# Quantised self-attention: one further product, its result unread, behind six of the eight weighings of a turn

## The chip, the cores and the metric

The kernel runs on one core of a Trainium2 chip. The metric is the time of one execution on the device in microseconds (us). The core has a matrix engine (TensorE, PE in the profile, its weight loads PEld), VectorE (DVE), ScalarE (ACT), GpSimd (POOL) and a queue that issues transfers (SP). TensorE's clock stands at one of two levels, 2.4 or 1.2 GHz; the profile gives the granted share of full speed, 1.00 or 0.50.

## What is computed

A decoder of two layers over x of 64 sequences x 64 positions x 256 features. Layer 0 is self-attention, cross-attention and a gated MLP, each with a residual and a layer norm. Layer 1 is a quantised self-attention, a grouped cross-attention and a product in fp8, again with residual and norm. The change lies in the quantised self-attention:

```python
WQ = _quant_weight(q_weight).T            # int4 weights, also WK, WV, WO
result, ch_bias, n = _chunk_decompose(hidden_states.reshape(bsz * tgt, H))   # int4 rows by chunks of 32
def proj(w_orig, w_dq_t, b):
    y = result @ w_dq_t + ch_bias @ w_orig.astype(jnp.float32).T
    return y.reshape(-1, H)[:n] + b
attn = jnp.einsum('bqhd,bkhd->bhqk', Q, K)          # 32 heads of 8 features
probs = jax.nn.softmax(attn, axis=-1)
ctx = jnp.einsum('bhqk,bkhd->bqhd', probs, V).reshape(bsz * tgt, H)
r2, cb2, n2 = _chunk_decompose(ctx)
out = (r2 @ WO + cb2 @ o_weight.astype(jnp.float32).T).reshape(-1, H)[:n2] + o_bias
```

## The kernel before

Six blocks follow each other, one for each sublayer; between two of them all engines meet. The quantised self-attention is the fourth, `quantised_attention_block`. Its 4096 rows are worked in 16 turns of 256 rows (four sequences). `four_deep` lays four turns over each other: in each pass of the loop an engine works on `new` (range of the chunks of x, its quantisation), `mid` (projections, scores, softmax, weighing), `old` (quantisation of the attended rows) and `oldest` (output projection, residual, norm). The order of the work on each engine is written out by hand in its `turn`; waits between engines are on semaphores.

A turn has eight units, u = 0 to 7, of 512 columns of scores each. TensorE's part for a unit is `scores` (L2276, products of 32 rows x 64 columns with 256 moving columns), `turn_probs` (L2288, four transposes of 128 columns) and `weigh` (L2305). `weigh(i, u)` makes eight small products: the turned probabilities of 64 rows stand still, and 18 columns of v (16 of values, 2 that sum the probabilities) move past them. They fill columns 0 to 287 of the bank `bO`; columns 288 to 511 are used by nothing. Its last product raises `weighed[u]`. For that signal wait: `take_pT` on ScalarE, which may then overwrite the buffer that the weighing has read four units before, and `take_att` on VectorE, which waits for unit 2 and unit 7, divides by the sums and leaves the attended rows.

The other work of TensorE in a turn is dense where it projects and thin elsewhere: `project_k` (L2225), `project_q` (L2235), `project_out` and `project_v` (L2243, L2245) move 256 columns past 128 x 128 weights; `spread_x` (L2197, L2208) moves 8 columns past 128 x 128 weights, `turn_cmax` (L2192) and `spread_att` (L2197) are small too. Each f32 product stands in the records as two instructions, a transpose as one. In the order of TensorE's `turn` (L2309 on), the weighings of units 4 and 7 frame the first two projections, and the rest of the turn after the projections reads: turn_probs 0, turn_att, weigh 0, turn_probs 1, scores, turn_probs 2, turn_cmax, weigh 1, turn_probs 3, spread_x, weigh 3, turn_probs 4, weigh 2, turn_cmax, turn_probs 5, spread_att, turn_probs 6, weigh 5, weigh 6, turn_probs 7, and then weigh 4 of the next pass ahead of project_k. VectorE's `restore` (L2433) makes the rows that project_k needs.

Of the kernel before, what the change touches and what calls it, by code (L numbers as in the profile page):

```python
# [1572 lines left out]
def this(i):  # L1573

    return nth(i.n, 1, 1)


def last(i):

    return nth(i.n, 1, 0)  # L1580
# [472 lines left out]
def quantised_attention_block(nc, sh):  # L2053
# [10 lines left out]
    PAIRS = 16  # L2064
    VW = 2 * W + 2
    M = ChunkQuantiser.M
    Q, K, V, O = range(4)
    with ExitStack() as ctx:
        looped = []

        def sb(name, shape, dt=F32):
            return ctx.enter_context(nc.sbuf_tensor("d_" + name, shape, dt))
# [13 lines left out]
        w = sb("w", [128, 4, C, D])  # L2086
# [18 lines left out]
        bS, bP, bO, bX = sh.bank[0:4], sh.bank[4], sh.bank[5], sh.bank[6:8]  # L2105
# [44 lines left out]
        def _(pe):  # L2150
            pe.wait_ge(w_step, 6)
            for n in range(4):
                for o in range(C):
                    for c in range(C):
                        op = pe.transpose(bS[n][:, c * 256 + o * 128:c * 256 + (o + 1) * 128], w_int[:, n, o, c * 128:(c + 1) * 128], sh.ident[:, :])
# [135 lines left out]
            def weigh(i, u):  # L2291
                if i is None:
                    return
                r, n = u // 4, u % 4
                pe.wait_ge(pT_taken[u], this(i))
                if r == 0:
                    pe.wait_ge(v_taken, this(i))
                    pe.wait_ge(att_ready[1], last(i))
                else:
                    pe.wait_ge(att_ready[0], this(i))  # L2300
                for c in range(C):
                    for p in range(2):
                        j = 8 * c + 2 * n + p
                        for b in range(2):
                            op = pe.matmul(bO[b * S:(b + 1) * S, j * VW:(j + 1) * VW], pT[:, u % 4, 2 * c + p, b * S:(b + 1) * S],  # L2305
                                           v[:, i.k, 2 * r + b, j, :], start=True, stop=True)
                op.then_inc(weighed[u], 1)

            def turn(new, mid, old, oldest):  # L2309
                weigh(old, 4)  # L2310
                project_k(mid, oldest)
                project_q(mid)
                weigh(old, 7)
                project_out(oldest, mid)
                scores(mid, 0, 0, 5, True)
# [4 lines left out]
                turn_probs(mid, 0, 7, True)  # L2320
                turn_att(old, mid)
                weigh(mid, 0)
                turn_probs(mid, 1, 0, False)
                scores(mid, 1, 1, 2, False)
# [449 lines left out]
```

## Time and profile before

| | |
|---|---|
| median of three runs | 3158.14 us (3135.93, 3158.14, 3161.92) |
| the profiled execution | 3147.52 us, its span 3145.4 us |
| mean granted clock of TensorE | 0.930 |
| TensorE busy over the span | 2807.8 us (89%) |
| weight loads | 2429.2 us (77%) |
| VectorE, ScalarE, GpSimd | 63%, 42%, 41% |

The span is the time from the first to the last instruction. Slices of the page are a fortieth of it (78.6 us); the quantised self-attention lies in slices 27 to 35. Busy time of a matrix product includes the time in which it runs down, so that products overlap in the records: the pace of a series is read from one start to the next. Start and duration of merged rows of the timeline belong to the whole group.

### The profile page before, as it was taken

The page shows a single profiled execution, that of the slowest core. Times are in us where ns is not written, and L with a number is a line of the kernel's source. Part 1 is how long each engine was busy: PE and PEld are TensorE (multiplying, and loading weights), DVE is VectorE, ACT ScalarE, POOL GpSimd, SP SyncE. Part 2 cuts the span into 40 slices and gives each one's busy share as a digit, 9 for nine tenths or more (in the row PEclk, how much of TensorE's full clock was granted, in tenths as well). Part 3 has the DMA queues.
Part 4 walks back from the last instruction along what each step waited for, and adds up shares of the span by engine and source line. Part 5 has one row for each costly group of instructions (what it writes and reads, how often), then busy time and mean ns, then how long its engine had stood idle before and what let it go on. Part 6 is the DMA issues. An engine that isn't in the chain of part 4 may idle for free. (4 is left out here: it accounts for less than half of the span.)

```text
span 3145.4 us, 62447 instructions
## 1 busy us (share of the span) xinstructions
PE 2807.8 (89%) x22416; PEld 2429.2 (77%) x22416; DVE 1988.1 (63%) x4026; ACT 1320.8 (42%) x3154; POOL 1278.0 (41%) x1605
## 2 busy tenths in 40 slices
PE   6999999995899999999999699967999999599994
PEld 6999999994788888888888688855777777477773
DVE  5555555554788888888888544434667665366666
ACT  2222222223666666666566422212333322166666
POOL 3111111112576766667676211112454444234444
PEclk9999999997999999999999899986889877699996
DMA  3000000002000000000000100010000000010001
GB/s 132 7 7 7 3 7 7 7 0 91 6 3 5 3 5 3 5 4 4 5 3 3 41 0 0 0 32 11 8 7 10 7 7 4 23 35 27 27 11 58
DMA packets 42646, 49.08 MB, mean 16 GB/s; under 512 B 4176, under 2 KB 33744, under 8 KB 42064
## 3 DMA queue, kind: packets, MB, share of 16 engines
q1 hardware_dynamic: 42576, 48.16, 4.6%
q8 instruction: 43, 0.70, 0.1%
q14 instruction: 27, 0.22, 0.0%
HBM read 35.57 MB, written 4.19 MB: 13 GB/s over the span
## 5 line engine op out<-in xcount | busy, mean ns | idle before, releaser
L1077 POOL TENSOR_TENSOR b_rows<-b_rows,b_swapped 128x512 f32<-128x512 f32 x160 | 204.1, 1284 | 133.4 <-DVE b_swapped L864 133.4
L1018 ACT ACTIVATE b_probs<-bank,b_shift,b_q_scale 128x128 f32<-128x128 f32 x512 | 227.8, 458 | 71.1 <-DVE b_shift L895 71.0
L504 POOL TENSOR_TENSOR a_probs<-a_probs,a_rs 128x512 f32<-128x512 f32 x64 | 66.8, 1044 | 324.3 <-DVE a_rs L403 317.1
L46 PE MATMUL bank<-a_xT,a_wq 128*128 128x256 f32 x512 | 153.8, 300 | 39.8 <-DVE a_xT L370 39.8
L1124 POOL TENSOR_TENSOR b_probs<-b_probs,b_rs 128x512 f32<-128x512 f32 x128 | 133.2, 1040 | 111.3 <-DVE b_rs L915 108.0
L2577 ACT ACTIVATE d_probs<-d_probs 128x512 f32<-128x512 f32 x128 | 78.5, 629 | 229.0 <-DVE d_probs L2474 229.0
L1087 POOL TENSOR_TENSOR b_rms<-b_rms,sh_minus_half 128x8 f32<-128x8 f32 (+1 forms) x128 | 169.6, 1325 | 10.6
L872 DVE TENSOR_REDUCE b_ss<-b_squares 128x4 f32<-128x512 f32 x192 | 125.2, 680 | 61.0 <-ACT b_squares L993 61.0
L46 PE MATMUL bank<-b_wo,b_oT 128*128 128x256 f32 x512 | 150.7, 294 | 1.4 <-DVE b_oT L838 1.4
L47 PE MATMUL bank<-a_xT,a_wq 128*128 128x256 f32 x512 | 148.7, 290 | 0.0
L48 PE MATMUL bank<-a_xT,a_wq 128*128 128x256 f32 x512 | 148.3, 290 | 0.0
L46 PE MATMUL bank<-a_wo,a_oT 128*128 128x256 f32 x512 | 147.5, 288 | 0.0
L124 POOL TENSOR_SCALAR sh_rstd<-sh_meanvar 128x2 f32<-128x2 f32 (+1 forms) x80 | 17.7, 221 | 319.4 <-DVE sh_meanvar L116 264.0
L48 PE MATMUL bank<-b_wo,b_oT 128*128 128x256 f32 x512 | 145.5, 284 | 0.0
L47 PE MATMUL bank<-b_wo,b_oT 128*128 128x256 f32 x512 | 144.8, 283 | 0.0
L47 PE MATMUL bank<-a_wo,a_oT 128*128 128x256 f32 x512 | 143.8, 281 | 0.0
L48 PE MATMUL bank<-a_wo,a_oT 128*128 128x256 f32 x512 | 143.8, 281 | 0.0
L1285 DVE TENSOR_TENSOR c_h<-c_silu,bank 128x512 f32<-128x512 f32 x64 | 44.0, 688 | 147.0 <-PE bank L48 146.0
L378 DVE TENSOR_TENSOR a_qT<-bank,a_cos 128x256 f32<-128x256 f32 x256 | 95.8, 419 | 64.5 <-PE bank L48 64.5
L465 ACT COPY a_pT<-bank 128x512 f32<-128x512 f32 x64 | 37.5, 586 | 234.5 <-PE bank L289 234.5
L729 PE MATMUL bank<-b_kT,b_qT 128*128 128x128 f32 x1024 | 135.2, 275 | 0.0
L2584 ACT COPY d_pT<-bank 128x512 f32<-128x512 f32 x128 | 74.9, 585 | 142.2 <-PE bank L2288 141.8
(347 smaller groups left out, 9432.6 us busy)
## 6 DMA issues: line engine op xcount, KB each, us to landing
a_xT_in<-in_xT SPq DMA_DIRECT2D x16, 256.0 KB, 2.5
sh_x<-in_x SPq DMA_DIRECT2D x1, 4096.0 KB, 25.0
b_ctx_in<-in_ctxT SPq DMA_DIRECT2D x32, 128.0 KB, 2.0
d_x_in<-sh_x SPq DMA_DIRECT2D x16, 256.0 KB, 2.3
e_x_in<-sh_x SPq DMA_DIRECT2D x16, 256.0 KB, 2.3
e_cT<-in_ctxT SPq DMA_DIRECT2D x32, 128.0 KB, 2.5
out<-sh_x SPq DMA_DIRECT2D x16, 256.0 KB, 2.1
a_qT<-in_L_attn_Wq SPq DMA_DIRECT2D x1, 2048.0 KB, 8.5
```

The lines of the kernel that those rows point to most:

```text
L46: pe.matmul(out, left[0], right[0], start=start, stop=False)
L47: pe.matmul(out, left[0], right[1], start=False, stop=False)
L48: return pe.matmul(out, left[1], right[0], start=False, stop=stop)
L378: last = dve.tensor_tensor(qT[:, g, :, 2 * u + hh, :], bA[u][:, hh * T2:(hh + 1) * T2].rearrange("p (b q) -> p b q", b=NB), cos_b, ALU.mult)
L729: op = pe.matmul(bS[:, o:o + 128], qT[:, g, b, 2 * p:2 * p + 2, :].rearrange("p h q -> p (h q)"), kT[:, g, b].rearrange("p a k -> p (a k)" ...
L872: dve.tensor_reduce(ss[:, unit, :], squares[:, unit % 2, :].rearrange("p (h e) -> p h e", h=R), AX.X, ALU.add).then_inc(summed[unit], 1)
L1018: op = act.activation(probs[:, g % 2, keys], bS[:, keys], ACT.Exp, bias=shift[:, g % 2, a:a + 1], scale=q_scale[:, g, a // 2, a % 2:a % 2 ...
L1077: pool.tensor_tensor(rows[:, unit, :], rows[:, unit, :], swapped[:, half, :], ALU.add).then_inc(added[unit], 1)
L1087: pool.tensor_tensor(ms, ms, sh.minus_half[:, 0:n], ALU.pow).then_inc(rms_ready[step], 1)
L1124: pool.tensor_tensor(pr, pr, rs[:, g % 2, :].unsqueeze(2).to_broadcast([128, R, 128]), ALU.mult).then_inc(probs_ready[g], 1)
L2577: act.activation(probs[:, u, :], probs[:, u, :], ACT.Exp, scale=SCALE).then_inc(exp_ready[u], 1)
L2584: act.copy(pT[:, u % 4, :, :], bP[:, :].rearrange("p (j n) -> p j n", j=4)).then_inc(pT_taken[u], 1)
```

## The change

Behind the eight products of `weigh`, for u % 4 = 0, 1 or 2 (units 0, 1, 2, 4, 5, 6), TensorE makes one more f32 product: the 128 x 128 identity stands still, 224 columns of the value weights `w[:, V, 0, 0:224]` move, and the result goes to columns 288 to 511 of `bO`, which nothing reads. That product, instead of the last of the eight, then raises `weighed[u]`. Units 3 and 7 stay as they were. The computation and its result are otherwise unchanged.

```diff
@@ -2304,6 +2304,8 @@
                         for b in range(2):
                             op = pe.matmul(bO[b * S:(b + 1) * S, j * VW:(j + 1) * VW], pT[:, u % 4, 2 * c + p, b * S:(b + 1) * S],
                                            v[:, i.k, 2 * r + b, j, :], start=True, stop=True)
+                if n < 3:
+                    op = pe.matmul(bO[:, PAIRS * VW:PAIRS * VW + 224], sh.ident[:, :], w[:, V, 0, 0:224], start=True, stop=True)
                 op.then_inc(weighed[u], 1)
```

## Rows read from the trace of the kernel before

**Rows 1.** The page: busy time of TensorE; busy tenths and granted clock by slice

```profile
PE 2807.8 (89%) x22416; PEld 2429.2 (77%) x22416; DVE 1988.1 (63%) x4026; ACT 1320.8 (42%) x3154; POOL 1278.0 (41%) x1605
PE   6999999995899999999999699967999999599994
PEclk9999999997999999999999899986889877699996
```

**Rows 2.** Busy time by stretch, each from one project_k to a later one

```profile
core 0: us, PE busy (x) PEld busy (x) DVE busy (x) ACT busy (x) POOL busy (x), PEclk, DMA share, GB/s
2350.64:2382.10 31.46, 29.51 (x307) 23.19 (x305) 21.67 (x45) 11.21 (x24) 15.08 (x25) 0.94 0.02 8
2382.10:2415.47 33.37, 31.66 (x309) 25.33 (x305) 24.08 (x52) 11.43 (x25) 18.19 (x33) 0.85 0.02 8
2515.40:2554.03 38.63, 36.91 (x306) 29.42 (x304) 23.95 (x52) 11.20 (x24) 17.93 (x32) 0.72 0.02 7
2221.05:2664.70 443.65, 420.18 (x3955) 333.41 (x3953) 297.02 (x625) 146.91 (x312) 216.16 (x365) 0.84 0.02 7
```

**Rows 3.** Waits of TensorE in 2221:2665: total us, times, longest us

```profile
PE bank L2288 <- ACT d_probs L2577: 8.3, 13, 0.6
PE bank L2179 <- ACT d_v L2569: 8.2, 13, 0.6
PE bank L2288 <- ACT d_pT L2584: 3.9, 13, 0.4
PE bank L2276 <- DVE d_probs L2474: 2.6, 13, 0.2
```

**Rows 4.** Timeline, clock 1.00 throughout: start us, us of the group, instructions

```profile
2298.67 1.03 PE L2243 MATMUL bank<-d_wq,d_qx_result 128*128 128x256 f32 x4
2299.53 1.03 PE L2245 MATMUL bank<-d_w,d_qx_spread 128*128 128x256 f32 x4
...
2303.48 0.65 PE L2305 MATMUL bank<-d_v,d_pT 128*64 128x18 f32 x16
2304.77 0.66 PE L2288 MATMUL bank<-sh_ident,d_probs 128*128 128x128 f32 x4 [0.64 <-ACT d_probs L2577]
...
2307.45 0.65 PE L2305 MATMUL bank<-d_v,d_pT 128*64 128x18 f32 x16
...
2310.82 0.65 PE L2305 MATMUL bank<-d_v,d_pT 128*64 128x18 f32 x16
...
2315.88 0.75 DVE L2433 TENSOR_TENSOR d_qx_result<-d_qx_whole,d_qx_scale 128x512 f32<-128x512 int32 x1
...
2317.26 1.99 PE L2225 MATMUL bank<-d_qx_result,d_wq 128*128 128x256 f32 x8
```

**Rows 5.** Timeline of a turn in which the clock falls at 2405.39

```profile
2402.01 0.65 PE L2305 MATMUL bank<-d_v,d_pT 128*64 128x18 f32 x16
...
2403.49 1.95 PE L2208 MATMUL bank<-d_qx_bias,d_w 128*128 128x8 f32 x16
2405.38 1.04 PE L2305 MATMUL bank<-d_v,d_pT 128*64 128x18 f32 x16
...
2407.40 1.05 PE L2305 MATMUL bank<-d_v,d_pT 128*64 128x18 f32 x16
...
2415.47 3.75 PE L2225 MATMUL bank<-d_qx_result,d_wq 128*128 128x256 f32 x8
```

**Rows 6.** Busy time and clock before and behind three falls

```profile
2402.00:2405.30 3.30, 3.30 (x39) 3.06 (x38) 2.67 (x5) 2.20 (x4) 2.08 (x3) 1.00 0.00 0
2405.40:2419.00 13.60, 13.36 (x109) 11.01 (x109) 6.37 (x16) 3.40 (x6) 6.30 (x12) 0.50 0.00 0
2443.00:2446.30 3.30, 2.82 (x44) 2.23 (x42) 3.16 (x9) 1.70 (x3) 1.66 (x4) 1.00 0.00 0
2531.70:2535.00 3.30, 2.09 (x28) 1.62 (x32) 3.30 (x7) 2.36 (x5) 0.62 (x3) 1.00 0.00 0
2535.20:2558.90 23.70, 23.46 (x170) 19.01 (x164) 11.57 (x27) 6.13 (x11) 9.81 (x19) 0.50 0.00 0
```

**Rows 7.** Groups in 2160:2700: busy us, mean ns of one, idle before

```profile
L2245 PEld LDWEIGHTS bank<-d_w,d_qx_spread 128*128 128x128 f32 x120 | 22.9, 190 | 3.0
```

## The prediction

> **What bounds the kernel now.** I read the page first. TensorE is busy for 89% of the span, far above every other engine, and its granted clock is full nearly everywhere except in the slices of the quantised self-attention, where it drops to 8, 6, 7 tenths [rows 1]. So two questions matter there: is TensorE the engine that sets the pace, and what would the pace be at full clock?
>
> The table by stretch answers the first. I cut it at the starts of project_k, one cut a turn. From the first cut to the last lie 13 turns in 443.65 us, 34.13 us each; TensorE is busy for 420.18 us of it, VectorE for 297.02 us [rows 2]. The list of waits says how much of the rest TensorE spends waiting: 8.3 + 8.2 + 3.9 + 2.6 = 23.0 us in 13 turns, 1.8 us a turn, always at the same four places [rows 3]. So a microsecond of work added to TensorE is a microsecond of time, unless it stands just ahead of one of these waits.
>
> The second comes from the clock column. Over the 13 turns the clock is 0.84, and since it is either 1.00 or 0.50, the time at the lower level is 2 x 0.16 x 443.65 = 142 us, 10.9 us a turn. The turn of 31.46 us starts at the lower level, for project_k alone [rows 2]; project_k takes 3.75 us at the lower and 1.99 us at the higher level, 1.76 us more [rows 4, 5]. A turn without any low time is therefore 31.46 - 1.76 = 29.7 us. The low clock costs 34.13 - 29.7 = 4.4 us a turn.
>
> What one fall costs: from the weighing behind spread_x to project_k it is 2317.26 - 2310.82 = 6.44 us at the higher level and 2415.47 - 2405.38 = 10.09 us at the lower, 3.65 us more; with project_k's 1.76 us that is 5.4 us for a low stretch of 13.6 us [rows 4 to 6], or 0.40 us for each low us. Check: 0.40 x 10.9 = 4.3 us a turn, against the 4.4 us above.
>
> Where the falls come is the heart of this case. Ten low stretches begin in the 13 turns, at three kinds of place. Six come where a thin stretch of weigh 1, turn_probs 3 and spread_x (sixteen instructions of 8 columns) has just run: 3.30 us of which TensorE was busy for 3.30 us, and yet the clock is 0.50 from 2405.40 on [rows 5, 6]. Two come just ahead of project_k, behind weighings 5 and 6 (the row 2443.00:2446.30) [rows 6]. Two come behind turn_probs 0, turn_att and weigh 0, with TensorE busy for 2.09 of 3.30 us; these are the dear ones, 23.7 us of low clock each and a turn of 38.63 us [rows 2, 6]. In all three TensorE was occupied with products of few columns or waiting; behind dense projections no fall stands in this stage, and low stretches end in project_k or project_q.
>
> **What the change adds.** Six products a turn, 96 in the stage, each two instructions of 224 columns. Nothing is removed or moved, no DMA is added and no engine but TensorE gets an instruction.
>
> Price at the higher level: four instructions of 256 columns start 2299.53 - 2298.67 = 0.86 us apart [rows 4], 0.215 us each; two of 224 columns make 2 x 0.215 x 224/256 = 0.38 us. At the lower level project_k takes 3.75/1.99 = 1.9 times as long, so 0.72 us. The load of the identity is priced at nothing: loads of 128 x 128 take 190 ns each [rows 7] and yet the instructions are 215 ns apart from start to start, so load and product lie over each other. By the Trainium skill, page "TensorE: Matmul & The Clock Gate", section "The mechanism", a load overlaps running products only when it goes to another group of rows; both loads of the added product would then stand bare, by the same page's section "LDWEIGHTS (loading the stationary operand)" at 107 ns each, which would be an estimated 17 us more for the 80 exposed products. The trace disagrees: 190 + 215 ns do not fit into the 215 ns between starts.
>
> What hides one of them: behind weigh 0 TensorE waits 0.64 us for ScalarE's exponentials [rows 4], 13 times in 13 turns [rows 3]. These do not depend on weigh 0, so the 0.38 us vanish in that wait. If the cover were gone it would be 16 x 0.38 = 6 us more. The other five are exposed: 5 x 0.38 = 1.9 us a turn.
>
> The later signal: `weighed[2]` comes 0.38 us later to VectorE's take_att, behind which the whole chain to restore is queued. Restore ends at 2316.63, project_k starts at 2317.26 [rows 4]: 0.63 us of room, and the products behind weighings 5, 6 and 4 add 3 x 0.38 = 1.1 us to it. So that costs nothing. ScalarE waits only for weighings four units back.
>
> What it may give back: the products stand in thin places. Behind weigh 0 one goes right into the stretch that preceded the two dear falls, and behind 5, 6 and 4 three go into the one ahead of project_k. I expect both of these kinds to go. But between the product behind weigh 1 and the one behind weigh 2 nothing is added: turn_probs 3, spread_x, weigh 3, turn_probs 4, weigh 2. What ran right before the six common falls, spread_x above all [rows 5, 6], is thus as thin as it was, and no added product stands in it. I expect these falls to stay, and the turns whose dear fall is gone to fall here instead: 6 + 2 = 8 falls in 13 turns, 0.62 a turn.
>
> The cost of a fall now has bounds. Four of the products (2, 5, 6, 4) lie in the low stretch. If it ends with project_k as before, each costs 0.34 us more than counted, and the fall 5.4 + 4 x 0.34 = 6.8 us. If the dense products raise the clock behind weigh 6, project_k and what lies ahead of it run at the higher level and the fall costs about half, 2.7 us. I take 5.4 us, between them.
>
> **Sum.** 29.7 + 1.9 + 0.62 x 5.4 = 29.7 + 1.9 + 3.3 = 34.9 us a turn, against 34.13: +0.8 us, in 16 turns +13 us (with the bounds of a fall: 33.3 to 35.8 us, -13 to +27 us). The profiled execution took 3147.5 us and would take 3160.5. It lies 10.6 us under the median; the three runs, whose mean is (3135.93 + 3158.14 + 3161.92)/3 = 3152.0 us, spread over 26 us, which is what a few falls more or fewer make (26/5.4 = 5). I put the 13 us on that mean: **3165 us**, slower by 0.2% against the median.
>
> **Rivals.** About 1% (32 us) is what a measurement of this kernel can tell from no change.
>
> *The clock is held (0.15).* If the product behind weigh 1 or weigh 2 reaches far enough to prevent the fall at spread_x too, all 4.4 us come back and only the 1.9 us are paid: 31.6 us a turn, 16 x (31.6 - 34.1) = -40 us, 3112 us. For it speaks that most turns of 31.4 us pass the same thin stretch without a fall [rows 2], so the fall is not far from not happening. Against it: the thin stretch itself gets nothing. It decides for faster once fewer than (34.13 - 31.6)/5.4 = 0.47 falls a turn are left.
>
> *Pure cost (0.22).* The falls stay as many and as long as they are, because the chip does not answer to what is added in these places, or answers by a fall a little later. Then five products are paid at the mean of both levels, 5 x (0.68 x 0.38 + 0.32 x 0.72) = 2.5 us a turn: +40 us, 3192 us. With a fall in every turn it is 29.7 + 1.9 + 5.4 = 37.0 us, +46 us. For it speaks that TensorE leads without slack; against it that two of three kinds of fall are preceded by the stretches that are filled.
>
> *The forecast (0.63):* most falls stay, the dear ones go, cost and gain nearly cancel; its own range is 3138 to 3182.
>
> **How the numbers follow.** The range of 3130 to 3196 leaves out most of the case of a held clock and the last tenth of pure cost. Faster by over 1% is 0.11 from the held clock and 0.02 from the forecast's lower edge: 0.13. Slower by over 1% is 0.15 from pure cost (3192 is just past 3190) and 0.04 from the forecast's upper edge: 0.19. The rest, 0.68, is within 1%.
>
> **What would show each step.** The cover: the wait of turn_probs 1 for ScalarE is about 0.26 us instead of 0.64. The price: the start of the instruction behind a weighing moves by 0.38 us at clock 1.00 and by 0.72 us at 0.50. The room: no wait of project_k for restore. The falls: by stretch, no 0.50 behind turn_att and weigh 0 and none beginning ahead of project_k, but still about six in ten turns with one behind spread_x; a turn without low time of 31.6 us. The forecast is wrong if the clock over the stage is near 1.00 (held), or if it stays at 0.84 with turns of 36 to 37 us (pure cost), or if turns without low time are longer than 31.6 us (the loads are bare or the late signal is paid).

## The result and the profile after

The changed kernel took 3191.87 us (median of four runs, 3190.92 to 3200.87), the kernel before 3151.51 us (3135.93 to 3161.92): a ratio of 1.0137, with a 95% interval of 1.0098 to 1.0176. It is slower by about 43 us, where 13 us had been forecast. The time lies inside the range given (3130 to 3196), close to its end, and almost on the value of the rival "pure cost"; being slower by over 1% had been given a chance of 0.19. Below it turns out that this rival's mechanism is not the whole of it.

The page of the changed kernel, its profiled execution 3192.19 us with a span of 3190.2 us, answers to [rows 1]:

```profile
PE 2856.0 (90%) x22608; PEld 2461.3 (77%) x22608; DVE 1987.7 (62%) x4026; ACT 1320.3 (41%) x3154; POOL 1280.2 (40%) x1605
PE   6999999995999999999999799949999999599993
PEclk9999999997999999999999899977888877799997
```

TensorE has 192 instructions and 48 us of busy time more; the others are unchanged. The table by stretch, cut at the starts of project_k as in [rows 2] (columns: length, busy time and instructions of PE, PEld, DVE, ACT and POOL, clock, DMA share, GB/s):

```profile
2222.08:2259.82 37.74, 36.60 (x318) 28.60 (x316) 22.78 (x48) 11.21 (x24) 16.68 (x28) 0.82 0.02 8
2410.51:2448.13 37.62, 36.48 (x317) 28.56 (x316) 22.82 (x48) 11.21 (x24) 16.64 (x28) 0.82 0.02 7
2673.77:2711.37 37.60, 36.45 (x317) 28.61 (x316) 22.78 (x48) 11.22 (x24) 16.65 (x28) 0.82 0.00 0
2222.08:2711.37 489.29, 474.43 (x4109) 371.52 (x4108) 296.38 (x624) 145.78 (x312) 216.49 (x364) 0.82 0.02 7
```

The 13 turns take 489.29 us instead of 443.65, 45.6 us more; the whole span grew by 44.8 us. So the loss is in these turns; what lies ahead of them is 1.0 us longer, and what lies behind them 1.9 us shorter. And they no longer vary: where turns of 31.4 to 38.6 us stood before, every one now takes 37.6 to 37.75 us at a clock of 0.82. The low time of a turn is 2 x 0.18 x 37.6 = 13.5 us: one low stretch in each turn. The first low stretch of these turns, and stretches around the sixth fall:

```profile
2249.20:2262.80 13.60, 13.36 (x79) 10.36 (x79) 4.96 (x13) 2.71 (x5) 5.04 (x10) 0.50 0.01 1
2433.40:2436.80 3.40, 3.40 (x48) 3.16 (x49) 2.17 (x5) 1.68 (x4) 1.37 (x3) 1.00 0.00 0
2436.90:2450.50 13.60, 13.35 (x87) 10.49 (x85) 4.96 (x13) 3.10 (x6) 5.43 (x10) 0.50 0.00 0
2450.60:2474.40 23.80, 22.90 (x235) 17.88 (x233) 17.79 (x35) 8.03 (x19) 11.21 (x18) 1.00 0.03 11
```

The first begins at 2249.1 and the sixth at 2436.9, (2436.9 - 2249.1)/5 = 37.6 us apart; the first comes 27.0 us behind the start of its turn's project_k, the sixth 26.4 us. So the place of the fall moves only slowly within the turn.

The timeline of the turn of the sixth fall (start, duration of the group, instructions; L2308 is the added product) shows what ran before it:

```profile
2427.58 0.65 PE L2305 MATMUL bank<-d_v,d_pT 128*64 128x18 f32 x16
2428.15 0.65 PE L2308 MATMUL bank<-d_w,sh_ident 128*128 128x224 f32 x2
2428.86 0.66 PE L2288 MATMUL bank<-sh_ident,d_probs 128*128 128x128 f32 x4
...
2431.54 0.65 PE L2305 MATMUL bank<-d_v,d_pT 128*64 128x18 f32 x16
2432.12 0.65 PE L2308 MATMUL bank<-d_w,sh_ident 128*128 128x224 f32 x2
2432.60 0.60 PE L2288 MATMUL bank<-sh_ident,d_probs 128*128 128x128 f32 x4
...
2433.45 1.95 PE L2208 MATMUL bank<-d_qx_bias,d_w 128*128 128x8 f32 x16
2435.33 0.65 PE L2305 MATMUL bank<-d_v,d_pT 128*64 128x18 f32 x16
2435.91 0.65 PE L2288 MATMUL bank<-sh_ident,d_probs 128*128 128x128 f32 x4
2436.49 0.76 PE L2305 MATMUL bank<-d_v,d_pT 128*64 128x18 f32 x16
2437.18 1.11 PE L2308 MATMUL bank<-d_w,sh_ident 128*128 128x224 f32 x2
2438.09 0.63 PE L2192 MATMUL bank<-sh_ident,d_qc_cmax 128*8 128x128 f32 x2
...
2442.33 1.11 PE L2308 MATMUL bank<-d_w,sh_ident 128*128 128x224 f32 x2
2443.37 1.05 PE L2305 MATMUL bank<-d_v,d_pT 128*64 128x18 f32 x16
2444.35 1.11 PE L2308 MATMUL bank<-d_w,sh_ident 128*128 128x224 f32 x2
2445.26 1.06 PE L2288 MATMUL bank<-sh_ident,d_probs 128*128 128x128 f32 x4
```

The clock falls at 2436.9, right at the end of the part that got no product: spread_x, weigh 3, turn_probs 4, weigh 2. Four of the six products then run at the lower level, where the next instruction starts 0.91 us (2437.18 to 2438.09, 2444.35 to 2445.26) or 1.04 us (2442.33 to 2443.37) later; at full clock, behind weigh 1, it starts 0.48 us later (2432.12 to 2432.60).

The waits of TensorE over these 13 turns answer to [rows 3]:

```profile
PE bank L2179 <- ACT d_v L2571: 8.3, 13, 0.6
PE bank L2288 <- ACT d_pT L2586: 3.2, 13, 0.2
PE bank L2276 <- DVE d_probs L2476: 2.6, 13, 0.2
```

The wait for the exponentials (8.3 us, 13 times) is gone from the list: the product behind weigh 0 lies in it.

### The profile page after: what moved, and what is told of

The parts are those of the page before. It is cut to its first block and busy times, and to the rows that moved or that the text cites. A ratio compares the mean times of both kernels' runs of the same rounds, so it can differ in the third digit from the quotient of the medians.

```text
span 3190.2 us, 62831 instructions
## 1 busy us (share of the span) xinstructions
PE 2856.0 (90%) x22608; PEld 2461.3 (77%) x22608; DVE 1987.7 (62%) x4026; ACT 1320.3 (41%) x3154; POOL 1280.2 (40%) x1605
## 5 line engine op out<-in xcount | busy, mean ns | idle before, releaser
L755 PE MATMUL bank<-b_pT,b_v 128*128 128x256 f32 x512 | 132.7, 382 | 1.7 <-DVE b_oT L838 1.1
```

The lines of the kernel that those rows point to most:

```text
L755: op = pe.matmul(bO[:, b * 256:(b + 1) * 256], v[:, b, g * HD:(g + 1) * HD], pT[:, g % 2, b].rearrange("p h q -> p (h q)"), start=True, st ...
```

## The experiments

The theory after the result: a fall is prepared by the thin part around spread_x, and the change leaves this part alone; **thin part**. The rival: the products at these places neither prevent nor cause anything and are only paid; **pure price**. A third came in with half the width: how often the clock falls depends also on the length of the turn, that is on where in a turn the last low stretch has left off; **position**. "Low time" below is from the clock of the 13 turns in the table by stretch. Each kernel ran beside the kernel before on the same chip, and its ratio is to that. A table by stretch is of one execution, which lies up to 8.4 us from the median of its kernel.

### All eight weighings

```diff
-                if n < 3:
+                if n < 4:
```

> The further product behind all eight weighings, units 3 and 7 included, so that the thin stretch behind spread_x gets one too. Thin-stretch theory (the clock falls in every turn because nothing was added between the product behind weigh 1 and the one behind weigh 2): the falls stop or become rare, a turn is 29.7 us of work at full clock plus seven exposed products of 0.44 us, 32.8 us, and the kernel takes about 3190 - 16 x (37.6 - 32.8) = 3113 us. Rival, pure price (the falls are not prevented by a product at these places): a turn keeps its low stretch of 13.6 us and gets two more products at 0.44 to 1.0 us, 38.5 to 39.2 us, and the kernel takes 3205 to 3216 us.

3213.28 us, ratio 1.0198 (1.0158 to 1.0238). The product behind weigh 3 does not stop the falls:

```profile
2643.90:2647.20 3.30, 3.30 (x50) 3.01 (x49) 1.41 (x3) 1.15 (x4) 1.30 (x3) 1.00 0.00 0
2647.40:2661.00 13.60, 13.35 (x80) 10.37 (x80) 4.96 (x13) 2.65 (x5) 5.00 (x9) 0.50 0.00 0
2227.02:2736.37 509.35, 494.51 (x4162) 387.80 (x4160) 296.37 (x624) 145.67 (x312) 216.03 (x364) 0.80 0.02 6
```

509.35/13 = 39.2 us a turn, and the time lies in the range of the pure price (3205 to 3216 us). The thin-part theory, in the form that one product in the part is enough, is refuted. Whether products inside spread_x itself are enough was left to the run with these.

### The product behind weigh 0 alone

```diff
-                if n < 3:
+                if u == 0:
```

> The further product behind weigh 0 alone. Both theories hold it to be free, since it lies in the wait for the exponentials. If it is this product that removed the dear falls behind turn_att and weigh 0, the turns of 38.6 us go and a turn takes 32.4 us on the mean (a fall behind spread_x in every other turn), 16 x (34.1 - 32.4) = 27 us less than before, about 3125 us. Rival (the dear falls are a matter of where in a turn the previous low stretch ended): as before, 3135 to 3162 us, with low stretches of over 20 us among the records.

3123.92 us, ratio 0.9916 (0.9885 to 0.9946), faster than before. The 13 turns, and a fall among them:

```profile
2214.62:2643.07 428.45, 412.20 (x3980) 324.65 (x3978) 295.95 (x622) 147.17 (x312) 214.84 (x361) 0.88 0.02 8
2400.00:2403.30 3.30, 3.30 (x39) 3.06 (x38) 2.67 (x5) 2.20 (x4) 2.08 (x3) 1.00 0.00 0
2403.50:2417.00 13.50, 13.26 (x108) 10.93 (x109) 6.37 (x16) 3.40 (x6) 6.30 (x12) 0.50 0.00 0
```

33.0 us a turn instead of 34.13, low time 7.9 us instead of 10.9. No low stretch of over 14 us begins in these turns; the falls that remain stand behind spread_x or just ahead of project_k. Most turns still last 31.5 or 33.4 us, as before ([rows 2]), so the product neither costs time nor shifts them. This sixth of the change, which lies in a wait, gives back on its own what was hoped for.

### Eight columns instead of 224

```diff
-                    op = pe.matmul(bO[:, PAIRS * VW:PAIRS * VW + 224], sh.ident[:, :], w[:, V, 0, 0:224], start=True, stop=True)
+                    op = pe.matmul(bO[:, PAIRS * VW:PAIRS * VW + 8], sh.ident[:, :], w[:, V, 0, 0:8], start=True, stop=True)
```

> The six products with 8 moving columns in place of 224. Two instructions of the kind of L2208 cost 0.23 us at full and 0.44 us at half clock, so the six cost about half of what the 224 columns do, 1.2 us a turn at full clock. If what a product gives back comes from its columns, nothing is given back here: the dear falls are there again and the kernel takes 3170 to 3200 us in spite of the cheaper products. If the columns give nothing back and are only paid, it is faster than the changed kernel by 5 x 0.21 to 5 x 0.5 us a turn, 3150 to 3173 us, with one low stretch of 13.6 us a turn.

3211.28 us, ratio 1.0195 (1.0154 to 1.0236): slower than with 224 columns, although each product is cheaper.

```profile
2223.69:2725.14 501.45, 483.26 (x4109) 391.22 (x4110) 296.73 (x624) 146.68 (x312) 215.99 (x364) 0.76 0.02 7
2469.70:2493.40 23.70, 23.45 (x163) 20.09 (x163) 9.86 (x24) 5.62 (x10) 8.93 (x16) 0.50 0.00 0
```

38.6 us a turn, low time 2 x 0.24 x 501.45/13 = 18.5 us against 13.5 us, and low stretches of 23.7 us are back. Pure price, which wanted 3150 to 3173 us, is refuted: the narrower product is the cheaper one (0.25 us from start to start behind weigh 1, 2245.92 to 2246.17, against 0.48 us), and yet the kernel is slower. With equal counts of instructions, 216 columns more a product go with 5.0 us less of low time a turn. How much of that the columns do and how much the shift of the turns that they bring is not told apart by this run.

### Half the width

```diff
-                    op = pe.matmul(bO[:, PAIRS * VW:PAIRS * VW + 224], sh.ident[:, :], w[:, V, 0, 0:224], start=True, stop=True)
+                    op = pe.matmul(bO[:, PAIRS * VW:PAIRS * VW + 112], sh.ident[:, :], w[:, V, 0, 0:112], start=True, stop=True)
```

> The six products with 112 columns in place of 224. Theory of a fixed repeat (every turn of the changed kernel has the same length and falls at the same place, since its length brings the next turn to the same position): products of half the width cost 0.27 us instead of 0.44, the turn gets another length, falls come in fewer than all turns (about 0.4 to 0.7 a turn), and a turn takes 33 to 34.3 us: 3115 to 3155 us. Thin-stretch theory alone (a fall in every turn because spread_x stays thin): a fall in every turn still, 29.7 + 5 x 0.27 + 5.7 = 36.8 us, 3177 us.

3167.45 us, ratio 1.0055 (1.0022 to 1.0089), between both expectations. The 13 turns took 457.85 us, 35.2 us each, at a clock of 0.86:

```profile
2223.66:2681.51 457.85, 439.79 (x4110) 352.26 (x4109) 296.49 (x624) 147.23 (x312) 216.59 (x364) 0.86 0.02 7
```

The low time is 9.9 us a turn, less than the changed kernel's 13.5 us although less was added. More columns are thus not simply more clock. Eleven falls begin in these turns, more than the 0.4 to 0.7 a turn expected; five of them last 6.8 us only and begin just ahead of project_k.

### Three products inside spread_x, on top of the change

```diff
                     for o in range(C):
+                        if (m, o) != (Q, 0):
+                            pe.matmul(bX[1][:, YB.stop:YB.stop + 216], sh.ident[:, :], w[:, V, 0, 0:216], start=True, stop=True)
                         at = YB.start + (m * C + o) * M
```

> The changed kernel, and three more such products (216 columns each, into unused columns of their bank) inside spread_x itself, between its groups of four instructions of 8 columns. If spread_x's thinness is what the clock falls by in every turn, the falls go although more work was added: a turn is 29.7 + 5 x 0.44 + 3 x 0.43 = 33.2 us instead of 37.6, and the kernel takes 3192 - 16 x 4.4 = 3121 us. If the falls come whatever stands there, it is slower: + 3 x 0.43 us a turn at full clock, 3212 us.

3156.62 us, ratio 1.0019 (0.9991 to 1.0047), against the change's 1.0137. Work was added and about 37 us were won. A turn without a fall, one with, and all 13:

```profile
2251.59:2284.44 32.85, 31.57 (x324) 25.22 (x323) 22.82 (x48) 11.21 (x24) 16.65 (x29) 1.00 0.03 10
2602.18:2640.82 38.64, 37.50 (x323) 29.78 (x323) 24.00 (x51) 11.22 (x24) 18.77 (x31) 0.82 0.02 7
2218.74:2675.21 456.47, 440.38 (x4188) 350.25 (x4187) 296.31 (x624) 145.78 (x312) 216.38 (x365) 0.93 0.02 7
```

The low time is 2 x 0.07 x 456.47/13 = 4.9 us a turn instead of 13.5. So the thin part in spread_x is what most of the changed kernel's falls need. It did not remove all: a fall in about every third turn remains, each with some 17 us at the lower level. The products behind 2, 5, 6 and 4 are in that stretch; whether it is longer by them was not tried. With these falls 3121 us was not reached.

### The same three with weigh 0's product only

```diff
-                if n < 3:
+                if u == 0:
```

(and the lines in spread_x as above)

> The product behind weigh 0 alone (in the wait, free) and the three products inside spread_x. Thin-stretch theory: both kinds of costly falls are gone, a turn is 29.7 + 1.3 = 31.0 to 31.3 us, 3148 - 16 x 2.9 = 3102 us, below both kernels. If the falls stay: 3124 (unit 0 alone) + 16 x 1.3 = 3145 us.

3105.66 us, ratio 0.9858 (0.9832 to 0.9883): the fastest kernel here, 1.4% below the kernel before.

```profile
2249.33:2280.14 30.81, 29.44 (x316) 23.30 (x312) 22.98 (x48) 11.32 (x25) 16.66 (x29) 1.00 0.03 10
2218.51:2624.54 406.03, 388.38 (x4060) 307.56 (x4056) 298.15 (x624) 147.16 (x313) 216.45 (x365) 0.98 0.02 8
```

31.2 us a turn, with one low stretch in 13 turns. The turn at full clock gives two prices: 30.81 - 29.7 = 1.1 us for three products in spread_x, and, with the turn of 32.85 us of the kernel above, 2.04 us for the five exposed products behind weighings, 0.41 us each.

### Two products in spread_x, and weigh 0's

```diff
-                        if (m, o) != (Q, 0):
+                        if (m, o) in ((Q, 1), (K, 0)):
```

> As with three products in spread_x and one behind weigh 0, but two in spread_x, ahead of its second and third group. Cheaper by 0.43 us a turn if two are enough to keep the clock: 3095 us. If they are not quite enough, a fall in one turn of five to three brings it to 3100 to 3125 us.

3108.4 us, ratio 0.9868 (0.9838 to 0.9898): the same as with three within the intervals. 424.87 us for 13 turns, 32.7 us each, clock 0.91: cheaper to place, but a shorter low stretch comes in every other turn.

### The three in spread_x alone

```diff
-                if n < 3:
-                    op = pe.matmul(bO[:, PAIRS * VW:PAIRS * VW + 224], sh.ident[:, :], w[:, V, 0, 0:224], start=True, stop=True)
```

(on top of the kernel with the lines in spread_x)

> The three products inside spread_x alone, none behind any weighing. The falls behind spread_x go; those behind turn_att and weigh 0, each with a low stretch of over 20 us, remain where they come about, as nothing stands there: 0.3 to 0.5 falls a turn, 33.2 to 34.3 us, 3130 to 3150 us. If the product behind weigh 0 does nothing, it is the same as with it, about 3102 us.

No verdict: the four runs took 3128.7, 3183.6, 3189.0 and 3193.8 us, and the profile is of one of the long ones. One kernel without any edit between the runs thus takes times some 60 us apart, which no other kernel here did; only the shortest run lies near what was expected (3130 to 3150 us). The trace of the long one shows which falls are left:

```profile
2397.80:2401.10 3.30, 2.38 (x36) 1.87 (x40) 3.30 (x8) 2.38 (x5) 0.88 (x4) 1.00 0.00 0
2401.20:2425.00 23.80, 23.56 (x169) 19.44 (x162) 10.33 (x24) 5.96 (x11) 9.44 (x17) 0.50 0.00 0
```

Eight falls begin in its 13 turns, every one behind turn_att and weigh 0 and with some 24 us at the lower level; none stands behind spread_x. With the product behind weigh 0 as well (3105.66 us, above) there is none of this kind. That agrees with one filler for each kind of fall; as the short run left no trace, it is a hint and not a proof.

### Weighings 0 and 1

```diff
-                if n < 3:
+                if u in (0, 1):
```

> The product behind weighings 0 and 1 only: one exposed product at full clock, none in the low stretch. Theory of position (how often the clock falls depends on where in the turn each turn's thin stretches come, which a change of 0.4 us in the turn's length shifts): a fall in every turn may set in here already, 29.7 + 0.4 + 5.4 = 35.5 us if each low stretch is 13.6 us, 34.0 us if they are shorter, 3140 to 3165 us, that is 16 to 40 us more than unit 0 alone. Rival (only the price of the added products counts): 3124 + 16 x 0.41 = 3131 us.

3149.06 us, ratio 0.9983 (0.9966 to 1.0000), against 0.9916 for unit 0 alone. One more product, whose price is 16 x 0.41 = 7 us, cost about 21 us (0.0067 x 3150).

```profile
2495.49:2529.61 34.12, 32.98 (x310) 26.02 (x308) 22.78 (x49) 11.21 (x24) 16.65 (x29) 0.85 0.02 8
2519.50:2522.80 3.30, 3.30 (x52) 2.97 (x51) 1.67 (x4) 1.58 (x4) 1.24 (x3) 1.00 0.00 0
2522.90:2533.10 10.20, 9.96 (x71) 8.15 (x71) 4.96 (x13) 2.65 (x5) 5.01 (x9) 0.50 0.00 0
2220.16:2666.14 445.98, 431.14 (x4006) 340.29 (x4004) 296.34 (x625) 145.78 (x312) 216.59 (x365) 0.84 0.02 7
```

The clock falls in every one of the 13 turns, nearly all of 34.0 to 34.1 us, as it does in the changed kernel's turns of 37.6 us. The product stands at full clock ahead of spread_x and nothing was taken from the thin part. That speaks for position, and against counting falls place by place as the prediction did. A turn made longer by 0.41 us of another kind of work was not tried. The mean turn is 34.3 us, against 34.1 us in the kernel before with its ten falls in 13 turns: the number of falls alone is not the cost, as each lasts 10.2 us here.

### Weighings 0, 4, 5 and 6

```diff
-                if n < 3:
+                if u in (0, 4, 5, 6):
```

> The product behind weighings 0, 4, 5, 6: the three ahead of project_k and the free one. If these products prevent only the two cheap falls ahead of project_k and are otherwise paid, at 0.41 us in turns without a fall and 0.9 to 1.0 us in the low stretch: with 0.7 falls a turn 29.7 + 1.2 + 0.7 x (5.4 + 1.0) = 35.4 us, 3148 + 16 x 1.2 = 3168 us. If the falls stop or are cut short by them: below 33 us a turn, under 3130 us.

3166.31 us, ratio 1.0047 (1.0028 to 1.0066), where 3168 was expected: the three products ahead of project_k are paid and give nothing back that shows. All 13 turns, and a fall at one of the added products:

```profile
2224.14:2676.11 451.97, 436.17 (x4057) 341.14 (x4056) 296.21 (x624) 147.17 (x312) 216.02 (x364) 0.87 0.02 7
2321.80 0.97 PE L2308 MATMUL bank<-d_w,sh_ident 128*128 128x224 f32 x2
2322.10:2328.70 6.60, 6.60 (x32) 5.32 (x32) 1.45 (x4) 0.58 (x1) 3.16 (x6) 0.50 0.00 0
```

The low time is 9.0 us a turn, 1.1 us more than with unit 0 alone. The time was met, the mechanism not: these products were to prevent the falls ahead of project_k, and four of the ten falls of these turns begin just there, each with 6.8 us at the lower level. Beside the kernel with three products in spread_x and weigh 0's (0.9858), this one has nearly the same work added: the place, and not the amount, makes the difference.

### 168 columns

```diff
-                    op = pe.matmul(bO[:, PAIRS * VW:PAIRS * VW + 224], sh.ident[:, :], w[:, V, 0, 0:224], start=True, stop=True)
+                    op = pe.matmul(bO[:, PAIRS * VW:PAIRS * VW + 168], sh.ident[:, :], w[:, V, 0, 0:168], start=True, stop=True)
```

> The six products with 168 columns instead of 224. Theory of position: between half the width (11 falls in 13 turns, some short, 35.2 us a turn) and full width (13 falls in 13, 37.6 us), the count need not lie in between; 0.6 to 0.9 falls a turn, 34.2 to 36 us, 3137 to 3166 us. Rival (a fall in every turn, and the width only sets the price): the turn is 37.6 - 5 x 0.25 x 0.7 = 36.7 us, 3177 us.

3162.25 us, ratio 1.0031 (1.0012 to 1.0050): not slower than half the width (1.0055), and far from the 1.0137 of 224 columns. Time does not rise evenly with the width: 56 columns more or less at the upper end are worth 1%. All 13 turns, and two low stretches:

```profile
2223.50:2690.62 467.12, 450.24 (x4109) 357.51 (x4109) 296.07 (x624) 146.76 (x312) 214.98 (x364) 0.85 0.02 7
2503.20:2516.70 13.50, 13.26 (x81) 10.73 (x80) 5.71 (x15) 2.30 (x5) 5.00 (x9) 0.50 0.00 0
2544.10:2550.80 6.70, 6.70 (x33) 5.53 (x33) 1.55 (x5) 0.58 (x1) 3.44 (x6) 0.50 0.00 0
```

The clock does fall in every one of these turns, 13 times, where position had wanted 0.6 to 0.9 falls a turn; but six of the falls begin just ahead of project_k and last 6.8 us, half of the others. So the rival was right on the number of falls and wrong on their price (3177 us), and what 224 columns make worse is how long the clock stays low.

## Why the prediction was right or wrong

**The bound**: right. TensorE sets the pace; the 13 turns grew by 45.6 us and the span by 44.8 us.

**The full-clock turn of 29.7 us and the cover**: right. Behind weigh 0 the next transposes start 1.28 us after the weighing (2427.58 to 2428.86), as before (1.29 us [rows 4]). The forecast had left 0.26 us of the wait; the list shows none of it, but the start is the same. For the 29.7 us: spread_x takes 1.88 us (2433.45 to 2435.33) without its three products and 2.97 us with them (2273.30 to 2276.27, in the kernel of ratio 1.0019), and 30.81 - 1.09 = 29.7 us.

**The price at full clock**: 0.38 us forecast, 0.41 us measured, between the two kernels with filled spread_x. By the Trainium skill (page "TensorE: Matmul & The Clock Gate", section "The mechanism") a load overlaps running products only when it goes to another group of rows; with 107 ns for each of two bare loads (same page, section "LDWEIGHTS (loading the stationary operand)") the price would be an estimated 0.59 us. The trace does not agree with that here.

**The price in a low stretch**: mis-sized, 0.72 us forecast, 0.91 to 1.04 us from start to start. The ratio of 1.9 was right (0.91 against 0.48 us at full clock); too small was the 0.38 us that it was applied to, which had been read from a series of like products.

**The room for the later signal**: right. project_k stands in no wait of TensorE.

**Which falls go**: right for the dear ones. No low stretch of over 14 us begins in the 13 turns. The product behind weigh 0 alone lowered the low time from 10.9 to 7.9 us a turn, and with 8 columns in place of 224 the long stretches were back. For the falls ahead of project_k it was right by luck: none begins there in the changed kernel, but the products there do not prevent them, as four such falls with weighings 0, 4, 5 and 6 and six with 168 columns show.

**"8 falls in 13 turns, 0.62 a turn"**: this is the step that failed. There is a fall in every turn, 13 in 13. The prediction had counted falls by their place in the trace of before and kept the six behind spread_x, as if whether a turn falls were settled within that turn. The kernel with weighings 0 and 1 shows that it is not: 0.41 us of work at full clock took it from nine falls in 13 turns to 13. The prediction's own formula with one fall a turn gives 29.7 + 1.9 + 5.4 = 37.0 us, and it named these +46 us beside the rival; measured are 37.6 us. The rest is 0.1 us of price and 0.5 us of the fall, which costs 37.6 - 29.7 - 2.0 = 5.9 us instead of 5.4. So of the 3.5 us a turn, 2.0 are the products at full clock, and 1.5 are the falls (5.9 us now, 4.4 before), products slowed by them included.

**The rivals.** Pure cost met the time (3192; its 2.5 us a turn come to 2.4, or 3191) but not the way: it held that the falls stay as they are, and they went from ten of three kinds, 142 us of low time, to thirteen of one kind, 2 x 0.18 x 489.29 = 176 us. That the measured time lies in the range at all is owed to the room that was left for this rival. The held clock needed under 0.47 falls a turn; products inside spread_x brought that about (0.93 and 0.98 of full clock; four falls and one in 13 turns), but not those behind weighings.

**Still open**: why a turn's length decides so much. The low stretch of each turn ends in the projections and the next fall comes at nearly the same place a turn later; the pattern repeats itself through 13 turns and through the runs (3190.9 to 3200.9 us, where the kernel before spreads over 26 us). What fixes it was not isolated, and no run changed the length of a turn without adding a product.

## What to carry to other kernels

Filling thin stretches of TensorE can pay, but only where the filler lies in a wait or in the thin stretch itself: one product in a wait gave 0.8%, and with three inside the thinnest part 1.4%, while the change, with five more products around that part beside the one in the wait, lost 1.4%. Look first for what runs right before the clock falls, and put the work there. Do not price falls one by one from one trace: a loop of many like turns can settle into one fall a turn when 0.4 us of work is added, so try several widths and places before judging the idea.

## What was not expected of the hardware

The clock held to a repeating pattern: with six products more in each, turns of 31.4 to 38.6 us became turns of 37.6 us to within 0.15 us. And the order by width: six products of 8, 112, 168 and 224 columns gave ratios of 1.0195, 1.0055, 1.0031 and 1.0137, so that the worst are the narrowest and the widest. A product of 224 columns takes about twice as long in a low stretch (0.91 to 1.04 against 0.48 us from start to start).
